# Regrouping the weighted sums of a two-layer attention kernel: three groups per block in place of four, maxima eight slots ahead

### What does this kernel compute?

```python
g_x = _proj(x, Wg, bg).transpose(0, 2, 1)        # (b, 4096, 32)
theta_x = _proj(x, Wt, bt).transpose(0, 2, 1)    # (b, 4096, 32)
phi_x = _proj(x, Wp, bp)                         # (b, 32, 4096)
f = jnp.einsum('bnd,bdm->bnm', theta_x, phi_x)
f_div_C = jax.nn.softmax(f, axis=-1)
y = jnp.einsum('bnm,bmd->bnd', f_div_C, g_x)
...
W_y = jnp.einsum('od,bdhw->bohw', Ww, y) + bw[None, :, None, None]
return W_y + x
```

### What was edited?

Only constants of the schedule change. The 8 steps of a block were issued as four groups of two behind tiles 12, 22, 30 and 38 (tile 6 of the next block), and are issued as three groups of two, three and three behind tiles 14, 24 and 37 (tile 5 of the next block). The slots run 8 tiles ahead of the block's end in place of 10, so block 0 has two slots in a tile four times in place of six, and the maxima of the next block are complete behind tile 23 in place of 21. The transposes back move from tile 28 to 24, where they stand directly in front of the second group; the transposes of the maxima and their copy move from tile 25 to 27; the copies of the sums and of the denominators by ScalarE and the folding on VectorE move by one or two tiles. The last block keeps its own schedule of projections, but has three steps, not two, behind its last tile.

```diff
@@ -817,19 +817,19 @@
 
 
         STEPS = MT // 4
-        STEPS_AFTER = {12: (0, 1), 22: (2, 3), 30: (4, 5), MT + 6: (6, 7)}
-        AFTER_COPY, AFTER_Y, AFTER_Z = 6, 8, 9
-        AFTER_OUT, AFTER_BACK = 20, 28
+        STEPS_AFTER = {14: (0, 1), 24: (2, 3, 4), MT + 5: (5, 6, 7)}
+        AFTER_COPY, AFTER_Y, AFTER_Z = 5, 10, 11
+        AFTER_OUT, AFTER_BACK = 20, 24
         END_OUT, END_BACK = {11: BLOCKS - 3, 25: BLOCKS - 2}, {17: BLOCKS - 3, 29: BLOCKS - 2}
         END_JOIN, END_COPY = 23, 4
         END_ADDED, END_QUADS = 5, {31: 5}
         SLOTS = 4 * CHUNKS
         SCALE_AFTER_SLOT = 9
         LOW_AFTER_SLOT = (3, 15)
-        LEAD = 10
+        LEAD = 8
         FIRST_LEAD, ROW_AT = 4, 3
-        TWO_AFTER = (3, 6, 9, 12, 15, 18)
-        AFTER_NMAX, AFTER_ROW, AFTER_ROW_COPY = SLOTS - 1 - LEAD, 25, 25
+        TWO_AFTER = (3, 8, 13, 18)
+        AFTER_NMAX, AFTER_ROW, AFTER_ROW_COPY = SLOTS - 1 - LEAD, 27, 27
 
         def out_after(g, t):
```

### Where does the old version spend its time?

How to read it: one execution, slowest core, us unless ns; L and a number is a source line. 1 busy time by engine, 2 the same in 40 slices (tenths; PEclk the granted TensorE clock), 3 DMA queues, 4 the chain that set the end, 5 groups by cost and what they waited for, 6 DMA issues and landing times.

```text
span 610.0 us, 10256 instructions; the slowest of 8 cores (597.2 to 610.0 us)
## 1 busy us (share of the span) xinstructions
PE 588.1 (96%) x3916; PEld 338.5 (56%) x3916; DVE 498.5 (82%) x768; ACT 341.4 (56%) x631; POOL 424.0 (70%) x249
## 2 busy tenths in 40 slices
PE   8989999979899999999999999999999999999995
PEld 3335545467656656565565656656566565566441
DVE  2378688798969988889798898988889888888993
ACT  2130231403211667767677777777677766767771
POOL 3026676698940348898898988989889898898400
PEclk9988888888887899999999999999999999999998
DMA  8511000000438577979779797797977979879600
GB/s 191 119 41 41 3 2 1 2 3 1 100 82 182 104 142 152 199 141 204 153 152 207 151 206 152 153 203 153 202 158 153 207 146 191 168 152 206 123 17 18
DMA packets 15233, 75.93 MB, mean 124 GB/s; under 512 B 2512, under 2 KB 2512, under 8 KB 7568
## 3 DMA queue, kind: packets, MB, share of 16 engines
q0 software_dynamic: 8352, 60.82, 49.9%
q1 hardware_dynamic: 6544, 14.18, 10.0%
q10 hardware_dynamic: 288, 0.27, 0.2%
HBM read 5.93 MB, written 2.10 MB: 13 GB/s over the span
## 4 chain that ended last, share of the span: by engine, by line
PE 82%; DVE 11%; issue 3%; ACT 2%; POOL 1%; DVEq 0%; POOLq 0%; ACTq 0%
PE ps L1156 20%; PE ps L1047 19%; PE ps L1071 18%; PE ps L602 7%; DVE tmax L1238 3%; PE ps L619 3%; PE ps L650 3%; PE ps L1098 2%; PE ps L651 2%; DVE av L413 2%; PE ps L681 2%; PE ps L584 1%; PE ps L1056 1%; DVE quads_late L1315 1%; PE ps L658 1%
## 5 line engine op out<-in xcount | busy, mean ns | idle before, releaser
L1238 DVE TENSOR_REDUCE tmax<-ps 128x1 f32<-128x512 f32 x512 | 317.7, 681 | 52.1 <-PE ps L1047 51.4
L1218 ACT ACTIVATE prob<-ps 128x512 f32<-128x512 f32 x512 | 266.4, 606 | 90.2 <-PE ps L1156 83.3
L1156 PE MATMUL ps<-th,ph 100*128 100x512 f32 x512 | 213.4, 423 | 1.0 <-ACT prob L1218 0.7
L1047 PE MATMUL ps<-ph,th 96*128 96x512 f32 x512 | 211.9, 416 | 0.3
L1156 PEld LDWEIGHTS ps<-th,ph 100*128 100x128 f32 x512 | 97.0, 191 | 79.2 <-issue 37.7
L1071 PE MATMUL ps<-prob,gt 128*32 128x512 f32 x1024 | 123.3, 598 | 0.1
L1047 PEld LDWEIGHTS ps<-ph,th 96*128 96x128 f32 x512 | 99.4, 194 | 23.1 <-DVE tmax L1238 6.2
L953 POOL TENSOR_TENSOR quads_late<-prob 128x2048 f32<-128x2048 f32 x22 | 101.1, 4595 | 13.6 <-ACT prob L1218 13.6
L554 POOL TENSOR_TENSOR acc<-acc,av 128x512 f32<-128x512 f32 x49 | 63.3, 1293 | 22.5 <-DVE av L413 18.3
L413 DVE TENSOR_TENSOR av<-ps,vp 128x512 f32<-128x512 f32 x72 | 47.6, 683 | 20.1 <-PE ps L651 20.0
L1071 PEld LDWEIGHTS ps<-prob,gt 128*32 128x32 f32 x1024 | 26.9, 109 | 60.9 <-issue 37.7
(11 more groups left out here) (109 smaller groups left out, 538.4 us busy)
## 6 DMA issues: line engine op xcount, KB each, us to landing
quads_late<-prob POOLq DMA_DIRECT2D x43, 1024.0 KB, 9.2
quads_early<-prob POOLq DMA_DIRECT2D x15, 1024.0 KB, 9.4
xw<-in_x SPq DMA_DIRECT2D x16, 297.0 KB, 5.3
out_dram<-osb SPq DMA_DIRECT2D x16, 128.0 KB, 9.2
th<-kp SPq DMA_DIRECT2D x16, 64.0 KB, 2.0
ph<-kp SPq DMA_DIRECT2D x16, 64.0 KB, 2.0
th<-kp SPq DMA_DIRECT2D x2, 512.0 KB, 8.5
ph<-kp SPq DMA_DIRECT2D x2, 512.0 KB, 9.3
```

Of the source, the lines that this page charges most:

```text
L1047: nc.tensor.matmul(ps[:, ring_bank("slot", n), :], th[j][0:KR, q0:q0 + P], ph[j][0:KR, (k // 4) * CH:(k // 4 + 1) * CH], start=True, stop= ...
L1156: nc.tensor.matmul(ps[:, score_bank(n), :], ph[j][0:KR + ROWS, t * P:(t + 1) * P], th[j][0:KR + ROWS, cols], start=True, stop=True).then_i ...
L1218: nc.scalar.activation(prob[:, prob_slot(g, t), :], ps[:, score_bank(MT * g + t), :], ACT.Exp).then_inc(exp_done, 1)
L1238: nc.vector.tensor_reduce(tmax[:, m % 2, k % 4, k // 4:k // 4 + 1], ps[:, ring_bank("slot", n), :], AX_X, ALU.max).then_inc(max_free, 1)
```

### How long did it take before?

| | before |
|---|---|
| median of 3 runs | 611.29 us (611.24 to 612.28) |
| the profiled execution, its own time | 611.76 us |
| its span on the slowest core (core 3) | 610.0 us, other cores 597.2 to 609.9 |
| PE busy | 588.1 us (96%) |
| DVE busy | 498.5 us (82%) |
| POOL busy | 424.0 us (70%) |
| ACT busy | 341.4 us (56%) |
| chain that ended last | PE 82%, DVE 11%, issue 3%, ACT 2% |

### What happened to the run time?

Run time went up by 1.1%.

The change makes the kernel slower: 618.4 us (617.61 to 618.61, 6 runs) against 611.98 us (611.24 to 612.28, 6 runs), a ratio of 1.0107 with a 95% interval of 1.009 to 1.0125. Forecast were 606.8 us and a range of 603.0 to 610.5.

The account below looks back on a forecast made before the run. TensorE was taken to set the pace, with no other engine ending a wait on it in layer 1. -5.0 - 2.0 - 0.7 + 0.9 + 2.3 = -4.5 us gave 606.8 us, 8 times in 10 between 603.0 and 610.5.

Parts of the forecast that it names:

- What one group costs: TensorE in the blocks: a group costs 0.33 us beyond its steps; one fewer in 15 blocks saves 5.0 us.
- Two slots moved out of block 0: Two slots leave block 0 and return in block 14, where scores already wait for exponentials: about 0.7 us saved.
- Transposes back placed in front of a group: On TensorE, 0.1 to 0.2 us of their 0.44 goes in 13 blocks: about 2 us saved.
- Waits for exponentials in the 13 tiles without a group: Between the groups at 24 and 37: 0.15 us of waits a block, 2.3 us lost in all.
- The folded sum: For the group at 14: ready at about the time it is wanted; no separate cost given.
- other side: Three steps at once starve VectorE and ScalarE; 13 tiles wait 0.7 us a block, giving 614 us; slower had chance 0.09.
- one more step behind the last tile: In the last block, one more step behind its last denominators: 0.9 us lost.

### Why was the prediction wrong?

The forecast was 606.8 us, from a TensorE that hardly waits and so gains what a group costs; measured were 618.4 us against 612.0 before. **The main cause of the loss is the end of the kernel, not the blocks in the middle.** With blocks 14 and 15 alone put back into their four groups the changed kernel took 612.7 us: 5.7 of the 6.4 us are gone. What the groups cost there is mostly TensorE at half its clock. Cores that did not have the low clock of 0.81 in layer 0 show the same: the slowest of them in any execution (outliers aside) spanned 599.6 us before, 605.5 with the change and 601.0 with the last two blocks in four groups.

**What one group costs: right.** The forecast took 0.33 us for each group beyond its steps. Before, a block had 4 x (1.85 + 0.43) = 9.12 us of groups and the scores behind them; after, 1.85 + 2 x 2.71 + 3 x 0.43 = 8.56. The fourth of those scores is now an ordinary one of 0.23 us, so 9.12 - 8.56 - 0.23 = 0.33 us are saved.

**Two slots moved out of block 0: right in kind, somewhat less than forecast.** The forecast gave them 0.7 us. From the first row copy to the copy of block 0's sums it was 33.33 us before and 32.00 after. One tile less (0.47), one group less (0.33) and two slots less (2 x 0.23 = 0.46) make 1.26 of the 1.33 us.

**Transposes back placed in front of a group: wrong.** The forecast let them save 0.1 to 0.2 us a block, 2 us in all. Four transposes took 0.44 us alone and 0.45 to 0.47 in front of the group. In their place came 0.16 us that was not forecast: the projection out (L1098) took 0.84 us after and 1.00 before, where its weights had waited 0.3 us for VectorE.

**Waits for exponentials in the 13 tiles without a group: right in kind, half of the size.** The forecast was 0.15 us a block. The chain after shows 0.39 and 0.32 us for scores that otherwise take 0.23, and one or two of 0.26: about 0.3 us.

**The folded sum "is ready at about the time it is wanted": wrong.** In the 9 tiles between the group of three at tile 37 and the next group, TensorE needs 0.43 + 17 x 0.233 = 4.4 us, and took 4.66; the group itself took 1.92 us in place of 1.85, so 0.33 us a block. Under the group of three VectorE has nothing to do (1.82 us idle). Behind it, five reductions 0.60 us apart and the folding of 0.69 end 4.5 us after the group of three does, and the nine reductions of the nine tiles with the folding are 6.1 us of VectorE for TensorE's 4.4. With the folding three tiles earlier the wait did not go away but grew: a slot then waited for VectorE, the stretch took 5.19 us in place of 4.66, and a block 25.75 us in place of 25.28. So VectorE's load in that short stretch is the limit, as far as these two places of the folding show; one between them was not run. That was the "other side" of the forecast, three steps at once starving the engines behind, but at 0.6 us a block with both waits, and not where most of the loss is.

**The sum in the middle.** -0.33 - 0.16 + 0.30 + 0.33 = +0.14 us a block; measured were 25.28 against 25.12, +0.16. Over the blocks, less the gain in block 0, that is about 1 us of loss where the forecast had a gain of 5.4 (5.0 + 2.0 + 0.7 - 2.3). With the middle blocks changed and the last two not, the kernel was 0.8 us slower than before.

**The end: the step that failed most.** The forecast charged 0.9 us for one more step behind the last tile and took the rest of the last blocks as it was. From ScalarE's last copy of a row of maxima to the end it took 44.33 us in the changed kernel and 39.07 with the last two blocks in four groups. Of these 5.26 us:

- 2.07 us: 24 matmuls of the last group of block 14, 4.78 us where they take 2.71 elsewhere
- 1.56 us: the 16 matmuls of the first denominators, 3.48 for 1.92
- 0.46 us: the last four transposes, 1.10 for 0.64
- 0.86 us: the third step behind the last tile, as forecast
- 0.31 us: the rest

So 4.1 of 5.3 us are TensorE at its lower level: the granted clock was 1.00 until 574 us, 0.64 in the next and 0.50, which is 1.2 GHz, from 575 to 581, where the kernel before had 1.00, 2.4 GHz, until 602 us. What TensorE did before it fell: from 570.1 us on the changed kernel gave it only scores and 4 transposes, at ScalarE's pace, without a slot and without a step. Of the 13 scores up to the group at 577.0 some seven had started when the clock fell. These lines are its timeline, core 1:

```profile
570.13 0.97 PE L1156 MATMUL ps<-th,ph 100*128 100x512 f32 x3
570.94 0.60 PE L1056 MATMUL ps<-consts,nmax 128*100 128x128 f32 x4
571.32 1.48 PE L1156 MATMUL ps<-th,ph 100*128 100x512 f32 x3
573.53 3.54 PE L1156 MATMUL ps<-th,ph 100*128 100x512 f32 x7 [0.73 <-ACT prob L1218]
577.00 4.80 PE L1071 MATMUL ps<-prob,gt 128*32 128x512 f32 x24
...
601.83 1.93 PE L1087 MATMUL ps<-quads_late,ones 128*32 128x512 f32 x8 [3.06 <-DVE quads_late L1315]
```

and these are the kernel before's, core 3, at the same tiles, with a group of two in between:

```profile
570.41 0.99 PE L1156 MATMUL ps<-th,ph 100*128 100x512 f32 x2 [0.29 <-ACT prob L1218]
571.33 1.92 PE L1071 MATMUL ps<-prob,gt 128*32 128x512 f32 x16
573.18 0.96 PE L1156 MATMUL ps<-th,ph 100*128 100x512 f32 x3
574.37 1.97 PE L1156 MATMUL ps<-th,ph 100*128 100x512 f32 x5 [0.22 <-ACT prob L1218]
576.27 1.92 PE L1071 MATMUL ps<-prob,gt 128*32 128x512 f32 x16
...
598.05 1.07 PE L1087 MATMUL ps<-quads_late,ones 128*32 128x512 f32 x8 [1.01 <-DVE quads_late L1315]
```

In the middle of the kernel the same 13 tiles carry a slot each, and the clock stays at 1.00. The second fall has the same form: steps 4 and 5 of block 15 were issued behind tile 30 before, so that TensorE waited 1.01 us for VectorE's last addition; after, it had no step to do there and waited 3.06 us. The cause was tested: with each score of the last 40 tiles issued twice and 12 matmuls ahead of the first denominators, none of whose results is used, the group took 2.78 us on all eight cores (slowed on five without them), the first denominators and the last transposes were slowed on none (on six each without them), and the clock stayed at 1.00 until the steps were done. That kernel was no faster (618.05 us): from the start of the group of three to the first denominators it took 26.5 us, in the change 24.8 on core 1 and 22.7 on a core whose group kept the full clock. The Trainium skill, "TensorE: Matmul & The Clock Gate", Part 1 on the HAM clock gate, says that "the default state is throttled, and activity releases the throttle"; the kernel with the extra matmuls agrees, with 2.71 us for the group on its chain and 4.78 without them.

**What stays open.** Which core's group is slowed is not the same everywhere: with block 15 alone in four groups four executions took 615.0 to 615.4 us and one 611.9, and in the latter the slowest core's group ran at full clock and those of four others did not. With the three groups only in the last two blocks of the kernel before, where slots run ten ahead, the loss was 0.6 to 3.7 us and not 5.7; that the lead of eight makes the fall likelier is an inference, no run changed it alone. And one execution of the kernel before, without a trace, took 618.3 us, as long as the changed one.

### What carries over to other kernels?

Putting work into fewer, larger bursts saves what a burst costs on the engine that is the limit, but take the two stretches between bursts one by one: each other engine idles under a long burst and must then fit its whole share into the gap, and one gap that is too short for one engine gives the saving back (here 0.33 us saved and 0.33 lost a block). Look at the end of a kernel by itself, where side work has run out and TensorE only follows another engine: the steps that seem to be worth collecting are there what holds its clock up, and what is moved behind the last wait is paid in full, at the lower clock too.

### What did the runs show of the hardware that was not expected?

- TensorE lost its full clock without standing still for long: in the 6.9 us ahead of the slow group, with 13 scores and four transposes, its longest idle time in the timeline is 0.73 us, and the granted clock fell from 1.00 to 0.50 within them. With each of those scores issued twice the clock stayed.
- The fall is not the same on all cores of one execution: 24 equal matmuls took 4.37, 4.80, 4.28, 3.35, 2.78, 2.78, 4.94 and 2.78 us on cores 0 to 7.
- Four float32 transposes cost the same 0.44 to 0.47 us whether float32r matmuls or float32 ones follow.
